# Order and grouping of the first loads and first splits of a four-layer conditioned residual chain

## The edit

The eight transfers that fetch the first batch's input tiles become four, each of two tiles, from the same three queues. The second batch's four transfers move from GpSimd's queue to SyncE's, behind the first three weight units and ahead of the fourth, and wait for nothing. ScalarE and VectorE split input tiles in pairs, and the order of their first operations changes; TensorE takes the halves of units 0 and 1 in turn. There are 13 matmuls on zeros, formerly 11. GpSimd's loads of constants wait for the first two units to be done. The loads of the low-rank factors, formerly together, come one at a time between weight units. The sizes and the number of real matmuls stay as they were.

```diff
--- before.py
+++ after.py
@@ -40,7 +40,7 @@
 IN_PARTS = 2
-WARM_MATMULS = 11
+WARM_MATMULS = 13
 SECOND_AT = [2 + 3 * o // 4 for o in range(OT)]
@@ -222,7 +222,7 @@
         last_stored = sem("last_stored")
         lora_loaded = sem("lora_loaded")
-        first_loaded = [[sem(f"first_loaded{b}{k}") for k in range(KT)] for b in range(PAIR)]
+        first_loaded = [[sem(f"first_loaded{b}{k}") for k in range(0, KT, 2)] for b in range(PAIR)]
         first_hi = sem("first_hi")
         first_split = sem("first_split")
         part_loaded = [sem(f"part_loaded{u}") for u in range(IN_PARTS)]
@@ -280,10 +280,6 @@
         def val_tile(o, j):
             return val[:, (o * HALVES + j) * N:(o * HALVES + j + 1) * N]
-        def first_tile(k, b):
-            return val_tile(k, 1)[:, b * TOKENS:(b + 1) * TOKENS]
         def by_batch(ap):
             return ap.rearrange("p (b n) -> p b n", n=TOKENS)
@@ -291,6 +287,20 @@
             return val[:, o * HALVES * N:(o + 2) * HALVES * N].rearrange("p (k j n) -> p k j n", k=2, j=HALVES)[
                 :, :, j, :]
+        def first_tiles(k, b):
+            return val_tiles(k, 1)[:, :, b * TOKENS:(b + 1) * TOKENS]
+        def first_parts(k, b, h):
+            at = k % HT * 2 * N
+            return act[SLOTS[0, 0][k // HT + 1, 2]][:, at:at + 4 * N].rearrange(
+                "p (k b h n) -> p k b h n", k=2, b=PAIR, h=2)[:, :, b, h, :]
+        def load_first(engine, k, b):
+            engine.dma_start(first_tiles(k, b), x[KT + k:KT + k + 2, :, b * TOKENS:(b + 1) * TOKENS].rearrange(
+                "k p n -> p k n")).then_inc(first_loaded[b][k // 2], 16)
         def f32_pair(s, k):
@@ -359,26 +369,23 @@
                 slot_free(u)
                 sp.dma_start(raw_slot(u) if src.dtype == F32 else raw_slot(u).bitcast(src.dtype), src).then_inc(raw_loaded[u % RAW], 16)
-            def load_lora_a(g, layer, table):
-                rows = rows_of(g, 1 + layer // 2, table.shape[0])
+            def load_lora_a(g, layer, table, b):
+                row = row_of(g, 1 + layer // 2, table.shape[0], b)
                 n = shared_layer(g, layer)
-                if n:
+                if n and b == 0:
                     sp.wait_ge(lora_ready, n)
-                for b in range(QUAD):
-                    sp.dma_start(lora_a_raw[:, b * KT * RANK:(b + 1) * KT * RANK], pick(table, rows[b])).then_inc(
-                        lora_loaded, 16)
-            def load_lora_b(g):
+                sp.dma_start(lora_a_raw[:, b * KT * RANK:(b + 1) * KT * RANK], pick(table, row)).then_inc(
+                    lora_loaded, 16)
+            def load_lora_b(g, layer, table, b):
                 if g:
                     sp.wait_ge(lora_added, 4 * HT * 2 * g)
-                for layer, table in ((3, lb3), (1, lb1)):
-                    rows = rows_of(g, 1 + layer // 2, table.shape[0])
-                    for b in range(QUAD):
-                        sp.dma_start(factors(lora_b_raw, layer, 0)[b:QUAD * RANK:QUAD, :],
-                                     pick(table, rows[b])).then_inc(lora_b_loaded, 16)
+                row = row_of(g, 1 + layer // 2, table.shape[0], b)
+                sp.dma_start(factors(lora_b_raw, layer, 0)[b:QUAD * RANK:QUAD, :],
+                             pick(table, row)).then_inc(lora_b_loaded, 16)
             def reload_lora_b(g, layer, b):
@@ -433,8 +440,7 @@
                         next_loaded[tile_at(j, o)], 16)
             sp.dma_start(ids_sb[:, :], ids).then_inc(ids_loaded, 16)
-            for k in range(KT - 2, KT):
-                sp.dma_start(first_tile(k, 0), x[KT + k, :, 0:TOKENS]).then_inc(first_loaded[0][k], 16)
+            load_first(sp, KT - 2, 0)
             sp.wait_ge(ids_loaded, 16)
             first_row = row_of(0, 0, w0.shape[0] // OT, PAIR)
@@ -445,6 +451,8 @@
                     sp.dma_start(half_unit(raw_slot(u), 1), half_unit(src, 1)).then_inc(raw_loaded[u], 16)
                 else:
                     load_unit(u, src)
+            for k in range(0, KT, 2):
+                load_first(sp, k, 1)
             for g in range(GROUPS):
                 rows = rows_of(g, 0, w0.shape[0] // OT)
                 for i in range(2 if g else len(FIRST_UNITS) // PAIR, OWN):
@@ -452,10 +460,14 @@
                     if g == 0 and RAW <= i < RAW + OT:
                         o = i - RAW
                         sp.dma_start(val_tile(o, 0), x[o, :, :]).then_inc(x_loaded[o], 16)
-                    if i == RAW + 2:
-                        load_lora_b(g)
-                    if i == OWN // 2 - 4:
-                        load_lora_a(g, 1, a1)
+                    n = i - RAW - 2
+                    if 0 <= n < QUAD:
+                        load_lora_b(g, 3, lb3, n)
+                    elif QUAD <= n < 2 * QUAD:
+                        load_lora_b(g, 1, lb1, n - QUAD)
+                    elif 2 * QUAD <= n < 3 * QUAD:
+                        load_lora_a(g, 1, a1, n - 2 * QUAD)
                 for i in range(PRODUCTS):
                     load_shared(g, 1, i, w1)
                     if g and i >= RAW - HI:
@@ -467,8 +479,9 @@
                     load_mask(g, i)
                     if g and i < RAW - HI:
                         load_shared_hi(g, 1, PRODUCTS - (RAW - HI) + i)
-                    if i == OWN // 2 - 4:
-                        load_lora_a(g, 3, a3)
+                    n = i - OWN // 2 + 4
+                    if 0 <= n < QUAD:
+                        load_lora_a(g, 3, a3, n)
                     if i % HT == 0 and OT <= i < OT + QUAD * HT:
                         reload_lora_b(g, 3, (i - OT) // HT)
                 for i in range(PRODUCTS):
@@ -549,20 +562,13 @@
                 pool.wait_ge(stored[t], 16 * (g + 1))
                 pool.dma_start(val_tile(o, j - 1), x[((g + 1) * HALVES + j - 1) * KT + o, :, :]).then_inc(val_loaded[t], 16)
-            for k in range(HT, KT - 2):
-                pool.dma_start(first_tile(k, 0), x[KT + k, :, 0:TOKENS]).then_inc(first_loaded[0][k], 16)
-            pool.wait_ge(part_loaded[1], 16)
-            for k in range(0, KT, 2):
-                pool.dma_start(val_tiles(k, 1)[:, :, TOKENS:N],
-                               x[KT + k:KT + k + 2, :, TOKENS:N].rearrange("k p n -> p k n")).then_inc(
-                    first_loaded[1][k], 16)
+            load_first(pool, HT, 0)
+            pool.wait_ge(units_done, 2)
             pool.dma_start(one[:, :], eye).then_inc(consts_loaded, 16)
             pool.dma_start(coeff_sb[:, :], coeff).then_inc(consts_loaded, 16)
             for n, b in enumerate((b1, b2, b3)):
                 pool.dma_start(bias[:, n * OT:(n + 1) * OT], b).then_inc(consts_loaded, 16)
-            pool.wait_ge(units_done, 1)
             pool.dma_start(aux_slot(0), w2_diag).then_inc(diag_loaded, 16)
             pool.wait_ge(diag_plus, 1)
             pool.dma_start(kept_diag, aux_slot(0)).then_inc(diag_kept, 16)
@@ -654,11 +660,9 @@
                 s = SLOTS[g, layer + 1][o // HT + 1, j + 1]
                 copy(part(s, o % HT, 0), by_batch(val_tile(o, j))).then_inc(own_hi, 1)
-            def first_part_hi(k, b):
-                act_e.wait_ge(first_loaded[b][k - k % 2 if b else k], 16)
-                s = SLOTS[0, 0][k // HT + 1, 2]
-                copy(part(s, k % HT, 0)[:, b, :], first_tile(k, b)).then_inc(first_hi, 1)
+            def first_hi_of(k, b):
+                act_e.wait_ge(first_loaded[b][k // 2], 16)
+                copy(first_parts(k, b, 0), first_tiles(k, b)).then_inc(first_hi, 1)
             def part_hi_of(u, c):
                 act_e.wait_ge(raw_loaded[u] if c else part_loaded[u], 16)
@@ -840,26 +844,22 @@
                 for n in range(3 * HT + 1, 4 * HT):
                     sum_hi(g, n)
-            for k in range(HT):
-                act_e.dma_start(first_tile(k, 0), x[KT + k, :, 0:TOKENS]).then_inc(first_loaded[0][k], 16)
+            for k in range(0, HT, 2):
+                load_first(act_e, k, 0)
             act_e.wait_ge(warm_ready, 1)
             copy(warm[:, 1:2], warm[:, 0:1])
-            for k in range(HT):
-                first_part_hi(k, 0)
+            first_hi_of(0, 0)
+            first_hi_of(2, 0)
             part_hi_of(0, 0)
-            for k in range(HT, HT + 2):
-                first_part_hi(k, 0)
+            first_hi_of(4, 0)
+            part_hi_of(1, 0)
+            first_hi_of(6, 0)
             part_hi_of(0, 1)
-            for k in range(HT + 2, KT):
-                first_part_hi(k, 0)
-            part_hi_of(1, 0)
             part_hi_of(1, 1)
             own_weight(0, 2)
-            for k in range(HT):
-                first_part_hi(k, 1)
+            for k in range(0, KT, 2):
+                first_hi_of(k, 1)
             own_weight(0, 3)
-            for k in range(HT, KT):
-                first_part_hi(k, 1)
             for g in range(GROUPS):
                 own_layer(g, 0)
                 shared(g, 1)
@@ -955,10 +955,9 @@
```

(42 more changed lines are left out.)

## The computation

```python
# x: (8, 256, 1024) float32
x = x + einsum('bsi,boi->bso', x, L0_weight[itok_B_3_7])            # own weight per batch
x = x + einsum('bti,oi->bto', x, W1) + b1 + 2.0 * (x @ A1[id1]) @ B1[id1]
x = x + einsum('bsi,oi->bso', x, W2) + b2 + coeff[b] * einsum('bsi,bio->bso', x, 2 * mask - 1)
x = x + einsum('bsd,od->bso', x, W3) + b3 + (x @ A3[id3].T) @ B3[id3].T
```

## The kernel as it stood

| | |
|---|---|
| time, median of 3 runs | 732.46 us (731.81 to 735.02) |
| profiled execution | 732.59 us, span 730.8 us |
| TensorE matmul (PE) busy | 722.3 us (99%) |
| weight load (PEld) / VectorE (DVE) / ScalarE (ACT) busy | 642.6 / 536.4 / 403.9 us |
| granted TensorE clock, mean | 0.998 of full speed |
| data moved | 201.11 MB, mean 275 GB/s |

### Its profile

The page is one execution under the profiler, slowest core; times in us unless marked ns, Lnnn a source line. Parts: engine busy times, 40 slices in busy tenths (PEclk is TensorE's granted clock), DMA queues, the critical chain, the costliest instruction groups (busy, mean ns, idle before and its releaser), DMA issues.

```text
span 730.8 us, 11138 instructions
## 1 busy us (share of the span) xinstructions
PE 722.3 (99%) x4299; PEld 642.6 (88%) x4299; DVE 536.4 (73%) x613; ACT 403.9 (55%) x512; POOL 112.7 (15%) x213
## 2 busy tenths in 40 slices
PE   8899999999999999999999999999999999999998
PEld 6788888888999999888888888888889999988886
DVE  4899789967898997993866888591289799658022
ACT  4665546445688996645344554433359799553210
POOL 4003111131111111141340050000001112001010
PEclk9999999999999999999999999999999999999999
DMA  8887999498489879789997699935537997755532
GB/s 302 291 325 226 370 335 413 154 372 312 166 290 355 299 242 352 271 288 406 409 406 236 231 282 401 386 112 198 199 119 261 319 328 268 267 216 173 192 135 105
DMA packets 62103, 201.11 MB, mean 275 GB/s; under 512 B 8210, under 2 KB 15122, under 8 KB 62050
## 3 DMA queue, kind: packets, MB, share of 16 engines
q1 hardware_dynamic: 42882, 131.35, 50.6%
q0 software_dynamic: 18592, 68.51, 25.9%
q10 hardware_dynamic: 576, 0.52, 0.2%
HBM read 153.70 MB, written 46.66 MB: 274 GB/s over the span
## 4 chain that ended last, share of the span: by engine, by line
PE 93%; DMA 4%; DVE 1%; SPq 1%; issue 0%; ACT 0%; POOL 0%
PE bank_pair L1313 17%; PE bank_pair L1251 15%; PE bank_pair L1234 13%; PE bank_pair L1233 13%; PE bank_pair L1235 13%; PE bank_pair L1320 8%; PE bank_pair L1265 8%; PE bank_pair L1344 3%; DMA w_lo_f<-w_dram 3%; PE bank_pair L1351 2%; DMA val<-x_dram 1%; DVE w_lo L882 0%; DVE act_f L1009 0%; SPq L391 0%; DVE lora_h L1051 0%
## 5 line engine op out<-in xcount | busy, mean ns | idle before, releaser
L882 DVE TENSOR_TENSOR w_lo<-w_lo_f,w_hi 128x1024 fp32r<-128x1024 f32 x146 | 177.7, 1219 | 44.6 <-ACT w_hi L607 44.6
L607 ACT ACTIVATE w_hi<-w_lo_f 128x1024 fp32r<-128x1024 f32 (+1 forms) x150 | 155.5, 1041 | 90.7 <-PE bank_pair L1265 30.4
L1233 PE MATMUL bank_pair<-act,w_hi 128*128 128x512 f32 x448 | 174.8, 390 | 0.0
L1234 PE MATMUL bank_pair<-act,w_hi 128*128 128x512 f32 x448 | 174.8, 390 | 0.0
L1235 PE MATMUL bank_pair<-act,w_lo 128*128 128x512 f32 x448 | 174.3, 389 | 0.0
L1251 PE MATMUL bank_pair<-act,w_hi 128*128 128x512 f32 x512 | 131.2, 398 | 2.8 <-ACT w_hi L607 2.4
L1313 PE MATMUL bank_pair<-act,w_hi 128*128 128x256 f32 x1024 | 133.3, 283 | 0.0
L1313 PEld LDWEIGHTS bank_pair<-act,w_hi 128*128 128x128 f32 x1024 | 127.5, 192 | 0.0
L604 ACT ACTIVATE val<-bank_pair,bias 128x512 f32<-128x512 f32 x96 | 64.1, 681 | 87.2 <-PE bank_pair L1235 78.4
L1251 PEld LDWEIGHTS bank_pair<-act,w_hi 128*128 128x128 f32 x512 | 93.3, 192 | 20.7 <-ACT w_hi L607 3.3
L929 DVE SCALAR_TENSOR_TENSOR w_lo_f<-w_lo_f,coeff_sb,aux 128x1024 f32<-128x1024 f32 x64 | 81.9, 1279 | 30.2 <-ACT w_lo_f L636 28.3
(11 more groups left out here) (54 smaller groups left out, 538.9 us busy)
## 6 DMA issues: line engine op xcount, KB each, us to landing
w_lo_f<-w_dram SPq DMA_DIRECT2D x90, 512.0 KB, 6.1
w_lo_f<-mask_dram SPq DMA_DIRECT2D x64, 512.0 KB, 4.2
kept_hi<-w_hi POOLq DMA_DIRECT2D x28, 512.0 KB, 6.3
kept_lo<-w_lo POOLq DMA_DIRECT2D x28, 512.0 KB, 7.7
aux<-w_dram POOLq DMA_DIRECT2D x32, 448.0 KB, 5.0
w_lo<-kept_lo SPq DMA_DIRECT2D x28, 512.0 KB, 3.7
w_hi<-kept_hi SPq DMA_DIRECT2D x28, 512.0 KB, 4.6
kept_b<-lora_b POOLq DMA_DIRECT2D x32, 256.0 KB, 9.6
```

What stands on the lines that cost most here:

```text
L607: return nc.scalar.activation(dst, src, ACT.Copy, scale=scale)
L882: tt(lo_slot(u), src, hi_slot(u).bitcast(F32), ALU.subtract).then_inc(split_ready, 1)
L1233: nc.tensor.matmul(dst, lhs_hi, moving_hi, start=start, stop=False, skip_group_check=more)
L1234: nc.tensor.matmul(dst, lhs_hi, moving_lo, start=False, stop=False, skip_group_check=more)
```

## On the chip

Run time went down by 0.71%.

The changed kernel takes 727.99 us (median; 727.39 to 729.11), the kernel before 732.52 us in the same comparison: a ratio of 0.9929, with a 95% interval of 0.991 to 0.9948, 4.5 us less. The profiled execution took 727.39 us, with a span of 725.6 us, 5.2 us shorter than before.

What follows compares the result with a forecast made beforehand. The prediction took TensorE, busy 99% of the span, as the bound. Waits and slow clock removed (3.9 us), against 0.4 us of warm-up with some 0.2 perhaps returning, gave about -3.8 us: 728.6 us, range 726.8 to 731.2.

Steps and rivals of the forecast that it cites:

- The gap before the fourth unit: Between third and fourth units and just behind: waits of 1.91 and 0.40 us and slow-clock 0.83 and 0.75 go, 3.9 us.
- all the fourth unit needs lands by some 15 us: Second batch's input, early part: about 4 MB can land by some 15 us; TensorE asks for it near 18 us.
- The busy TensorE carries it to the end: From the early units to the kernel's end: the sum of about -3.8 us is carried unchanged.
- factors have slack: Low-rank factors' loads: not waited for and with slack later; no size given.
- the sum: Whole kernel: all terms together give about -3.8 us.
- The longer warm-up: Kernel start: 13 matmuls on zeros end near 8.0 us, adding 0.4 us, of which some 0.2 us may return.
- The constants: GpSimd's loads of constants: not waited for and with slack later; no size given.
- The rest: Alternating the halves and loading pairs: remove no matmul and no wait longer than 0.51 us.

## Looking back

### Why the prediction was right in time, and where a step failed

**The main cause.** The kernel became 4.5 us faster (727.99 against 732.52 us; ratio 0.9929, 0.991 to 0.9948) because the second batch's input now lands before TensorE needs it, and because the factors' loads no longer hold up the weights behind them, so that the time won is not lost again 35 us later. Undoing either one in the changed kernel costs all or most of the gain: with the input back on GpSimd's queue behind its wait it ran at 1.004 of the kernel before (1.0021 to 1.0059), with the factors' loads back in bunches at 0.9982 (0.9962 to 1.0001). The first of these overstates the input's part, since in the changed order of splits late input also holds up the fourth unit's weights, and TensorE waited 5.66 us there, formerly 1.91. The clocks of all executions fit: the six of the changed kernel had a mean granted clock of 0.999 or 1.0, and of the 54 of the kernel before that later runs were compared with, 49 had 0.993 to 0.998.

**The gap before the fourth unit: right.** The prediction added two waits (1.91 and 0.40 us) and the slow clock behind them (0.83 and 0.75 us) to 3.9 us. In the trace the third and fourth units with the gap between them went from 9.98 to 5.59 us, 4.39 us less. Its estimate that all the fourth unit needs lands by some 15 us held as well: ScalarE had split that input by 14.39 us and began on the unit's weights at 15.02.

**"The busy TensorE carries it to the end" and "factors have slack": wrong.** This step failed. The prediction took the time won early as won for good, since TensorE is busy 99% of the span, and gave the factors' loads no price, since nobody waited for factors. That was true, but SyncE issues loads in program order, and eight factor loads in a bunch, with the reads of their ids, stood in its queue, and in the kernel before 12 us passed without a weight unit (18.11 to 30.28 us), where the changed kernel issues one every 2.6 to 3.0 us. The kernel before hid this, since its late start left the splits of the other half just in time. The last split was done at 59.7 us, and the unit that needs it, the twelfth behind the one at 24.95 us, began at 58.47, with its eighth matmul near 60.1 (start and length in us, kernel before):

```profile
58.99 0.68 DVE L972 TENSOR_TENSOR act<-val,act 128x512 fp32r<-128x512 f32 x1
58.47 2.00 PE L1251 MATMUL bank_pair<-act,w_hi 128*128 128x512 f32 x8
```

That is some 0.4 us of slack. With the input moved and the factors left in bunches, TensorE came to that point 2.7 us earlier and waited 2.41 us there for a split of input, and the granted clock fell to 0.50, the 1.2 GHz level; the kernel ran at 1.0024 of the kernel before (0.999 to 1.0057), no gain at all. With the factor loads also one at a time between units the last split was done 3.0 us earlier, the wait was gone, and it ran at 0.9956 (0.9936 to 0.9977). In the changed kernel with bunches the wait was 2.92 us and the time 3.9 us more. So the sum held only because the change spreads those loads, a part to which the prediction gave no value, and in that the good number is luck. The factors spread without the input moved weren't tried.

**The longer warm-up: a term without effect.** The prediction charged 0.4 us for two more matmuls on zeros and gave 0.2 back. With 13 in place of 11 alone the kernel before ran at 0.9991 (0.9974 to 1.0009), and the changed kernel with 11 at 0.9909 (0.9887 to 0.9931): no difference clear of the noise either way. The first real matmul did come 0.39 us later, but it was the first weights that it waited for (0.79 us of idle time ahead of it), not the zeros.

**The first two units: missed in the profile.** They took 5.79 us, formerly 7.36. Most of this is the clock, which in the profiled execution of the kernel before rose only after the real work had begun: its first four 512-column matmuls took 2.07 us, the changed kernel's 1.19. It isn't credited to the change: the same eleven matmuls on zeros, started at 2.03 us, took 5.06 us in one execution of the old code and 4.17 us in the profile of the kernel with the input moved, so the moment of the rise differs between executions. In the profile of the kernel before with 13 matmuls on zeros, where the clock had risen by then, the two units took 6.29 us; the 0.5 us that remain may be the new order, which wasn't tried alone. The Trainium skill, page "TensorE: Matmul & The Clock Gate", Part 1 on the HAM clock gate, says that the number of slow matmuls at a kernel's start varies from run to run; these traces agree, with 5.06 and 4.17 us for the same eleven. The profiled spans differ by 5.2 us and the medians by 4.5 mainly because the changed kernel's profile is of the fastest of its six executions (727.39 us).

**The constants: about 1 us, seen in traces and not settled by time.** The prediction said that they aren't waited for, and left out that their transfers take the place of others. In the kernel before they stood behind the second batch's input in GpSimd's queue and were issued at 11.8 us. Moving that input alone sets them free at 2.5 us, amid the first weights; the change's new wait puts them at 14.3. With that wait taken out, the changed kernel had 0.9944 (0.9922 to 0.9965) against 0.9929 (0.991 to 0.9948), and TensorE waited 1.45 us for the first half of the second unit, which ScalarE began to split at 11.09 us in place of 8.69. In the three profiles with early constants that split began at 10.07 to 11.09 us, in the six others at 8.07 to 9.36. The Trainium skill, page "DMA: Bandwidth & Descriptors", section "Queues, rings and completion order", says that each DMA engine takes its queues in turn, packet by packet; by that rule small transfers on one queue delay weights on another, and the trace agrees in direction.

**The rest: nothing seen.** The transfers by pairs, the new order of the first splits and the halves in turn weren't tried one by one. Two kernels that differ in these three and the two more zeros alone, both with the input moved, the factors spread and the constants early, had 0.9944 (0.9922 to 0.9965) with them and 0.9956 (0.9936 to 0.9977) without them: 0.9 us, well within the noise.

### What to carry to other kernels

Before a removed wait is booked as a gain, follow the engine that becomes earlier to the next place where it meets another queue, and read the slack there in the trace: here it was some 0.4 us, and a gain of 2.7 us turned into a wait of 2.4 us and a fall of the clock. When a transfer and its wait leave a queue, look at what stood behind them: here the constants moved up by 9 us, into the busiest stretch, without a line of theirs being touched. Transfers that nobody waits for still delay those behind them in an in-order queue, so small loads are better issued one at a time between large ones. When one part of a change is tested alone and gives nothing, look in its trace for the new wait before the part is dismissed.

### What the runs showed of the hardware

Idle stretches shorter than 3 us lowered TensorE's clock: 2.92 us of waiting was followed by 4 us at a mean granted clock of 0.58, and 1.91 us, 1.20 us of work and 0.40 us of waiting by a stretch at 0.53. Near 2 us it went either way: behind 1.99 us of waiting (kernel before with 13 matmuls on zeros) eight matmuls took 3.67 us, formerly 2.00, and behind 2.00 us (changed kernel with 11, near 124 us) none was slow. Where the clock fell, the work behind the wait took 1.5 to 2.4 us longer: 1.7 us behind a wait of 1.99, 0.83 + 0.75 = 1.6 behind the 2.31 us in the kernel before, 1.5 behind 2.41, 1.7 behind 2.92 and 2.4 behind 5.66 us. So a wait of 2 to 3 us that lowers the clock costs one and a half times its length to nearly twice.

At a kernel's start the column of the granted clock can mislead. In the kernel before it shows 1.00 from 4 to 12 us, yet four matmuls that take 1.19 us at the upper clock took 2.07 us at 7.61; the length of the matmuls has to be read there.

SyncE spent 8.73 us in the kernel before on eight factor loads whose rows are read from a table of ids, 1.1 us each, where plain weight loads took 0.33 us each. One such load placed between two units took 0.51 to 0.64 us in the changed kernel, so the issues themselves are about half of it. The reads of the ids stand between them.
